# Pair rows, second attention and second feed-forward: another order of splits, turns and the last division

## The edit

In the pair stage ScalarE makes two full F32 rows in every fourth round where it made them in every second; VectorE makes the others and TensorE multiplies these as F16. In the second attention the turn of the maxima (`place_b`) goes behind the weighted sums; for the last unit VectorE divides straight from PSUM, without ScalarE's copy, and the early projection products of the two row tiles are ordered one by one around the last ones. In the second feed-forward one lower split of the `down` weights is made before the turned input and the others behind the halves, one block ahead where it was two.

```diff
--- before.py
+++ after.py
@@ -315,13 +315,12 @@
             order.append((after[part],))
         if part in idle:
             order.append(("busy", SIM_BANKS[1], idle[part]))
-    order.append(("act_row", 0, 1))
     rounds, behind = [], []
     for tile in range(NT):
         for r in range(16):
             order.append(("pair", tile, r))
-            if r % 2 and (tile, r) != (NT - 1, 15):
-                order.append(("act_row", tile + (r + 2) // 16, (r + 2) % 16))
+            if r % 4 == 1:
+                order.append(("act_row", tile, r + 2))
             if r % 2:
                 for step in behind:
                     order.append(("layer2", *step))
@@ -681,8 +680,8 @@
                 pe.wait_ge(p.pair_in_made, n + 1)
                 for which in range(2):
                     pe.wait_ge(p.mid_made, 2 * (n - 2) + which + 1)
-                    if r % 2 and g and which:
-                        pe.wait_ge(p.act_row_made, 8 * tile + r // 2 + 1)
+                    if r % 4 == 3 and g and which:
+                        pe.wait_ge(p.act_row_made, 4 * tile + r // 4 + 1)
                         for half in range(2):
                             s = nc.tensor.matmul(ps[F2 * half:F2 * half + F2, bank + which, :], p.w2_scaled[:, :],
                                                  p.pair_in[:, (4 * n + 2 + half) % N_PAIR, :], start=True, stop=True)
@@ -810,7 +809,7 @@
             dve.wait_ge(p.words_made, 2 if tile == 0 else 3)
             for g in range(2):
                 n = 32 * tile + 2 * r + g
-                for i in range(2 if r % 2 and g else 4):
+                for i in range(2 if r % 4 == 3 and g else 4):
                     dve.wait_ge(p.pair_out, 2 * (n - N_PAIR // 4) + i // 2 + 1)
                     row = tile * P + 32 * (2 * g + i // 2) + 2 * r + i % 2
                     s = nc.vector.tensor_scalar(p.pair_in[:, (4 * n + i) % N_PAIR, :],
@@ -1331,7 +1330,7 @@
 WU, WD = ND * 2 * P, D
 UP_ROOMS = (2, 3)
 AHEAD = (1, 2)
-DOWN_ROOMS, DOWN_AHEAD = (2, 3), 2
+DOWN_ROOMS, DOWN_AHEAD = (2, 3), 1
 
 
 def feed_forward_weights(k, mem):
@@ -1394,10 +1393,10 @@
     first, last = NI * call, NI * call + NI
     order = [("load", u) for u in range(first + RING, first + RING + MORE)] if call else []
     order += [("root",)] + [("norm", t) for t in range(tiles)]
+    if call:
+        order.append(("split_down", first))
     order += [("turned",)] + [("operand", f) for f in range(ND)]
     order += [("split_up", u) for u in range(first + 1, first + AHEAD[call])]
-    if call:
-        order += [("split_down", u) for u in range(first, first + DOWN_AHEAD)]
     for u in range(first, last):
         order.append(("up", u))
         if u + AHEAD[call] < last:
@@ -1695,16 +1694,16 @@
                 order.append(("place_b", 1))
             if NT * n + t and maxima:
                 order.append(maxima.pop(0))
-            if n and t == 0 and n + 1 < UNITS:
-                order.append(("place_b", n + 1))
             if t:
                 order.append(("weighted_b", n, t - 1))
             elif n:
                 order += [("weighted_b", n - 1, NT - 1), ("leave_b", n - 1)]
+            if n and t == 0 and n + 1 < UNITS:
+                order.append(("place_b", n + 1))
             if n == UNITS - 1 and t == 2:
-                order.append(("early_b", 0))
-    order += [("weighted_b", UNITS - 1, NT - 1), ("leave_b", UNITS - 1), ("early_b", 1)]
-    return order + [("project_b", t) for t in range(NO)]
+                order += [("early_b", 0, c) for c in range(UNITS - 1)]
+    order += [("weighted_b", UNITS - 1, NT - 1), ("leave_b", UNITS - 1), ("early_b", 1, 0), ("project_b", 0)]
+    return order + [("early_b", 1, c) for c in range(1, UNITS - 1)] + [("project_b", 1)]
 
 
 def attention_b(k, w, mem, order):
@@ -1861,12 +1860,11 @@
             s.then_inc(weighted_done, 1)
         elif kind == "early_b":
 
-            t, = at
+            t, c = at
             pe.wait_ge(w.proj_loaded, 16)
             pe.wait_ge(divided, NO * (UNITS - 1))
             pe.wait_ge(max_made, HU * UNITS)
-            for c in range(UNITS - 1):
-                nc.tensor.matmul(ps[:, t, :], out_t[:, c, t * P:t * P + P], w.proj[:, c, :], start=c == 0, stop=False)
+            nc.tensor.matmul(ps[:, t, :], out_t[:, c, t * P:t * P + P], w.proj[:, c, :], start=c == 0, stop=False)
         elif kind == "project_b":
             t, = at
             pe.wait_ge(divided, NO * (UNITS - 1) + t + 1)
@@ -1914,6 +1912,16 @@
                                     ALU.max).then_inc(max_made, 1)
         elif kind == "leave_b":
             n, = at
+            if n == UNITS - 1:
+                dve.wait_ge(weighted_done, NT * UNITS)
+                dve.wait_ge(divided, NO * n)
+                for t in range(NO):
+                    part, sums = slice(t * P, t * P + P), slice(OWN + t * P, OWN + t * P + P)
+                    nc.vector.reciprocal(r_sums[:, part], ps[:, OUT_BANK, sums]).then_inc(r_sums_made, 1)
+                    dve.wait_ge(r_sums_made, NO * n + t + 1)
+                    nc.vector.tensor_tensor(out_t[:, n, part], ps[:, OUT_BANK, part], r_sums[:, part],
+                                            ALU.mult).then_inc(divided, 1)
+                return
             dve.wait_ge(out_made, n + 1)
             for t in range(NO):
                 part = slice(t * P, t * P + P)
@@ -1976,12 +1984,13 @@
                                  scale=SCALE).then_inc(ex_made, 1)
         elif kind == "leave_b":
             n, = at
+            if n == UNITS - 1:
+                load_function(k, ACT.Sqrt)
+                return
             act.wait_ge(weighted_done, NT * (n + 1))
             act.wait_ge(divided, NO * n)
             nc.scalar.activation(leaving[:, :, :].rearrange("p h s -> p (h s)"), ps[:, OUT_BANK, :],
                                  ACT.Copy).then_inc(out_made, 1)
-            if n == UNITS - 1:
-                load_function(k, ACT.Sqrt)
 
     def gpsimd(kind, *at):
         if kind == "turned_b":
```

## The computation

```python
def attn_a(x):                       # heads 32, head size 2
    xn = ln(x) * gamma + beta
    h = xn @ W1.T                                        # 512 rows x 128 features
    pair = relu(h[:, :, None, :] - h[:, None, :, :] + b1)   # every row against every key
    pair = relu(pair @ W2.T + b2)                        # 128 -> 64
    sim = (pair @ W3.T)[..., 0] + b3                     # 64 -> 1, diagonal set to 0
    mask = 0 at the 51 largest of each row, -inf elsewhere
    q, k, v = split(xn @ Wqkv.T + bqkv, 3)
    return x + softmax(q @ k.T / sqrt(2) + mask) @ v @ Wout.T + bout
def attn_b(x):                       # heads 16; lam from the four lambda vectors
    q1, k1, q2, k2, v = split(x @ W_attn)
    score = softmax(scale * (q1 @ k1.T - lam * q2 @ k2.T))
    return (1 - LAMBDA_INIT) * (score @ v) @ W_proj
def ffn(x):                          # 512 -> 2 x 2048 -> 512
    gate, up = split(x @ w_gate_up.T, 2)
    return (silu(gate) * up) @ w_down.T
x = x + attn_a(ln(x)); x = x + ffn(ln(x)); x = x + attn_b(ln(x)); x = x + ffn(ln(x))
```

## Where the time went without the edit

| What | Value |
|---|---|
| Median of 3 runs | 725.48 us (725.23 to 726.31) |
| The profiled execution | 724.47 us |
| Its span on the slowest core | 723.2 us |
| Busy TensorE, VectorE, ScalarE, GpSimd | 96%, 63%, 60%, 24% |
| VectorE's pair rows (L816) | x448, mean 489 ns |
| ScalarE's full rows (L926) | x64, mean 712 ns |
| TensorE's F32 products of those rows (L687) | x128, median 591 ns |
| Second feed-forward, chain: first two `down` groups | 2.05 us, then 1.39 us |
| Second feed-forward, chain: `up` groups behind them | 3.95 us, then 2.87 us |

### One profiled run, no edit

How to read it: one execution, slowest core, us unless ns; L and a number is a source line. 1 busy time by engine, 2 the same in 40 slices (tenths; PEclk the granted TensorE clock), 3 DMA queues, 4 the chain that set the end, 5 groups by cost and what they waited for, 6 DMA issues and landing times.

```text
span 723.2 us, 11310 instructions; the slowest of 8 cores (721.7 to 723.2 us)
## 1 busy us (share of the span) xinstructions
PE 695.9 (96%) x4425; PEld 401.2 (55%) x4425; DVE 458.5 (63%) x882; ACT 431.0 (60%) x700; POOL 175.5 (24%) x117
## 2 busy tenths in 40 slices
PE   7999999999999999899999899999998999998998
PEld 3354334343343343444543358888886785458997
DVE  5968769979997987976673275322335556455333
ACT  1878888888888880566776544344332335554552
POOL 2000000000007006995000013545420510015551
PEclk9999999999999999999999999999999999999999
DMA  4041000000000000000000067422232290049400
GB/s 106 1 142 34 1 2 1 1 1 2 2 1 1 1 3 0 1 1 1 2 1 2 0 196 222 135 88 87 88 101 74 51 211 3 1 124 312 132 1 29
DMA packets 15574, 39.16 MB, mean 54 GB/s; under 512 B 3377, under 2 KB 8001, under 8 KB 15138
## 3 DMA queue, kind: packets, MB, share of 16 engines
q1 hardware_dynamic: 14946, 37.89, 18.0%
q10 hardware_dynamic: 576, 0.56, 0.3%
HBM read 32.33 MB, written 0.52 MB: 45 GB/s over the span
## 4 chain that ended last, share of the span: by engine, by line
PE 87%; DVE 6%; ACT 2%; DMA 1%; SPq 1%; issue 1%; POOL 0%; DVEq 0%; ACTq 0%
PE ps L694 21%; PE ps L1480 18%; PE ps L1490 9%; PE ps L709 8%; PE ps L1189 4%; PE ps L1155 4%; PE ps L1133 4%; PE ps L687 4%; PE ps L203 3%; PE ps L1858 2%; DVE pair_in L816 1%; PE ps L1843 1%; PE ps L1804 1%; PE ps L1817 1%; SPq L2010 1%
## 5 line engine op out<-in xcount | busy, mean ns | idle before, releaser
L816 DVE TENSOR_SCALAR pair_in<-key_words,row_words 128x512 f32<-128x512 f32 x448 | 185.0, 489 | 17.8 <-PE ps L694 16.9
L916 ACT ACTIVATE pair_mid<-ps,row_bias 128x512 f32<-128x512 f32 x224 | 147.7, 689 | 31.3 <-PE ps L694 26.7
L694 PE MATMUL ps<-pair_in,w_hi 128*64 128x512 f16 x896 | 145.2, 389 | 1.4 <-DVE pair_in L816 1.3
L694 PEld LDWEIGHTS ps<-pair_in,w_hi 128*64 128x64 f16 x896 | 50.5, 108 | 75.6 <-DVE pair_in L816 16.5
L1221 DVE TENSOR_REDUCE maxes<-ps 128x2 f32<-128x1024 f32 x64 | 74.9, 1220 | 26.0 <-PE ps L1133 26.0
L694 PE MATMUL ps<-pair_in,w_lo 128*64 128x512 f16 x448 | 87.9, 387 | 0.0
L1262 ACT ACTIVATE ex<-ps 128x512 f32<-128x512 f32 x112 | 61.3, 595 | 28.6 <-PE ps L1155 27.6
L1578 POOL TENSOR_TENSOR ffn_up_lo<-ffn_raw,ffn_up_hi 128x1024 fp32r<-128x1024 f32 x18 | 46.1, 2563 | 102.8 <-ACT ffn_up_hi L1552 102.4
L1520 DVE TENSOR_TENSOR ffn_inner<-ffn_silu,ps 128x512 f32<-128x512 f32 (+1 forms) x32 | 17.7, 553 | 70.4 <-PE ps L1480 67.9
L709 PE MATMUL ps<-pair_mid,w_slide 128*32 128x512 f32 x512 | 61.6, 598 | 0.0
L1570 ACT ACTIVATE ffn_in_hi<-ffn_inner 128x512 fp32r<-128x512 f32 (+1 forms) x32 | 16.8, 525 | 70.9 <-DVE ffn_inner L1520 70.9
(11 more groups left out here) (261 smaller groups left out, 1174.6 us busy)
## 6 DMA issues: line engine op xcount, KB each, us to landing
ffn_raw<-in_w_ffn SPq DMA_DIRECT2D x32, 768.0 KB, 5.0
stack<-qk_halves SPq DMA_DIRECT2D x16, 192.0 KB, 4.2
lam_in<-in_lambdas SPq DMA_DIRECT2D x1, 1024.0 KB, 5.8
wb_raw_k<-in_wb_qk SPq DMA_DIRECT2D x1, 1024.0 KB, 11.6
wb_raw_v<-in_wb_v SPq DMA_DIRECT2D x1, 1024.0 KB, 14.4
wb_q<-in_wb_qk SPq DMA_DIRECT2D x1, 1024.0 KB, 13.4
wb_proj<-in_wb_proj SPq DMA_DIRECT2D x1, 1024.0 KB, 16.7
stack<-qk_halves SPq DMA_DIRECT2D x8, 128.0 KB, 2.8
```

The source lines that it names most:

```text
L694: s = nc.tensor.matmul(ps[F2 * half:F2 * half + F2, bank + which, :], w_part[:, :], words.rearrange("p (s two) -> p s two", two=2)[:, :, o ...
L816: s = nc.vector.tensor_scalar(p.pair_in[:, (4 * n + i) % N_PAIR, :], p.key_words[:, :], p.row_words[:, row:row + 1], None, ALU.min)
L916: nc.scalar.activation(p.pair_mid[:, n % NG, which, :], ps[:, bank + which, :], ACT.Relu, bias=bias).then_inc(p.mid_made, 1)
```

## Forecast, written ahead of the run

TensorE was taken to bound the pair stage and nearly all the rest, with VectorE close behind in the pair stage. Gains of 1.3, 2.1 and up to 4.1 us summed to 7.5, 7.0 kept: 718.5 us, range 715.0 to 722.5.

## On the chip

Run time went down by 0.74%.

The kernel after takes 720.79 us, the one before 725.89 us on the same chip (medians of four executions each); the ratio of the times is 0.9926, with an interval of 0.9906 to 0.9947. That is 5.4 us, or 0.74%, faster; the interval is 3.8 to 6.8 us. The profiled execution took 719.87 us and has a span of 718.6 us on its slowest core, against 723.2.

The account below looks back on a forecast made before the run.

Parts of the forecast that it names:

- the three parts: Whole kernel: pair stage 1.3 us gained, second attention 2.1 gained, second feed-forward up to 4.1 gained.
- up to 4.1 gained: Second feed-forward: TensorE's 2.41 us wait before the first down group goes, and 1.7 us more if the clock stays up.
- 1.7 forecast: Second feed-forward: groups slow after the idle (3.95 us against 2.87, 2.05 against 1.39) recover 1.7 us at full clock.
- about 1.0 us: Second attention: with weighted sums ahead of the turn of the maxima, about 1.0 us comes back at each of two places.
- hardly moves: End of second attention: same five projection matmuls follow the last sums; some 0.3 us wait, first tile's addition and statistics earlier.
- the wait of 0.3 us for the first division: End of second attention: TensorE may wait some 0.3 us for the first division.
- 3.6 gained, 2.3 lost, 1.3 gained: Pair stage: 3.6 us gained by cheaper groups, about 2.3 lost in the fourth tile, net 1.3 gained.
- The gain: Pair stage: 16 of 32 full-row groups become F16 groups at 0.29 us each, 1.2 us less TensorE work per tile.
- The loss: Pair stage, fourth tile: VectorE sets the pace, four rounds needing about 15.9 us against TensorE's 14.9; about 2.3 us lost.
- The strongest other side: VectorE, saturated in three tiles, stalls TensorE 1 us per four rounds, 12 us or so, about 731 us; slower had 0.04.

## Review

### Why the prediction was right, and where its steps were off

The prediction was 718.5 us, from a sum of 7.5 us of which 7.0 were kept; measured are 720.79 us, 5.4 us less than before by the ratio of 0.9926. The direction, the parts that pay and the range of 715.0 to 722.5 were right; that two of the three parts came out almost as forecast (2.1 for the second attention, where 2.5 were gained and 0.5 lost, and 1.3 for the pair stage) was luck, as errors in them cancelled. The main cause of the outcome is the removal of two waits of TensorE: with the second feed-forward's new order alone its stage became 3.4 us shorter (721.55 to 722.73 us for the whole, against 726.43), and with the turn of the maxima moved alone the weighted sums took 32.1 us where they took 34.6 (723.21 and 723.57 us for the whole). The rest of the change nets to less than a microsecond.

**Second feed-forward: "up to 4.1 gained"; measured 3.4.** The mechanism was right in both halves. TensorE's wait before the first `down` product fell from 2.41 to 0.48 us, since VectorE no longer makes two lower splits (5.38 us) ahead of the first inner product. What is left is the low half of the inner product, which took 2.20 us beside GpSimd, and 0.43 before, when GpSimd stood idle. The Trainium skill, SBUF — State Buffer, section "Who interferes with whom", says that a VectorE instruction with two SBUF inputs contends with a GpSimd instruction that reads SBUF; the trace agrees: this one has two SBUF inputs, and the inner product just before it, with one input in PSUM, took its usual 0.42 us beside the same GpSimd instruction. The other half is the clock. Behind the wait 1.5 us came back, against 1.7 forecast: the forecast set the first `down` group after the wait against 1.39 us, what later groups take, but behind a wait it takes 1.63 us at the full clock too. That the slow groups were the clock's is shown: with ten unused matmuls put in the wait, and nothing made earlier, the stretch behind it fell from 64.2 to 62.7 us on all eight cores. The fall is not certain, though: in three runs with this wait unchanged (the new pair stage alone, three tiles of it, the new end of the attention alone) 5 of 22 cores had 62.7 us all the same. So the new order is worth 1.9 us on any core and 1.5 us more on most.

**Turn of the maxima: "about 1.0 us" at each of two places; measured 2.5 us in all.** The idle time fell from 1.32 to 0.32 us at the turn, as forecast. The size was somewhat low: ScalarE's copy of the finished sums and what follows it start earlier as well, and each place gave about 1.25 us. Which of these gave the last quarter of a microsecond was not separated.

**End of the attention: "hardly moves"; measured 0.5 us lost.** The forecast had the wait of 0.3 us for the first division, and set against it that the first row tile's addition comes earlier. This step failed: the feed-forward waits for the last product of the second row tile, and four of five products stand behind the wait (0.35 us), so that the last starts 0.46 us later. The addition of the first tile was never on the path. With this part alone the kernel took 727.16 us against 726.21 (ratio 1.0017, 1.0007 to 1.0028).

**Pair stage: "3.6 gained, 2.3 lost, 1.3 gained"; the stage did become 1.3 us shorter (252.4 to 251.1), but both terms were too large and made up for each other, by luck.** The gain: an F32 group, the products of two full rows, was priced at 0.29 us over an F16 one, 0.97 against 0.68. Measured are 0.19. The 0.97 was that of the group just ahead of the second layer and the 0.68 that of a group inside the F16 run, but the step into the second layer is 0.1 us longer than the others with either kind (0.32 against 0.22 us behind F16 products, 0.54 against 0.43 behind F32 ones), so that step is paid with either kind and does not belong in the difference.

The loss: VectorE was to set the pace through the fourth tile. A row was priced at up to 0.49 us, the mean length of its instruction, but rows in a row start 0.40 us apart, as neighbours overlap. Timeline of VectorE before (core 5), then after in the fourth tile (core 0):

```profile
130.12 5.64 DVE L816 TENSOR_SCALAR pair_in<-key_words,row_words 128x512 f32<-128x512 f32 x14
...
137.20 5.63 DVE L816 TENSOR_SCALAR pair_in<-key_words,row_words 128x512 f32<-128x512 f32 x14
```

```profile
239.89 6.42 DVE L815 TENSOR_SCALAR pair_in<-key_words,row_words 128x512 f32<-128x512 f32 x16
...
247.76 5.63 DVE L815 TENSOR_SCALAR pair_in<-key_words,row_words 128x512 f32<-128x512 f32 x14
...
254.83 6.43 DVE L815 TENSOR_SCALAR pair_in<-key_words,row_words 128x512 f32<-128x512 f32 x16
```

Four rounds now have 30 rows and two top-k steps and took VectorE 14.94 us (239.89 to 254.83), not 15.9, beside 14.95 of TensorE (7.57 + 7.38). Nor was VectorE near its limit before, when it was busy 15.06 of 15.20 us: 14 rows and a step took 7.08 us (130.12 to 137.20), so the 28 rows and two steps of four rounds 14.2; it was busy because it made rows ahead. The fourth tile does lose, but at one place: beside GpSimd's early keys rows start 0.65 us apart, there are now 16 of them before the next top-k step where there were 14 (10.64 us against 9.07), and TensorE waits once more, 1.25 us. After that it waited no more. With the change in three tiles only, the stage took 250.4 to 250.5 us; so the first three tiles give 1.9 us and the fourth takes 0.7.

**Why the whole shows 5.4 us where the stages add up to 6.7.** The two agree within the interval of 3.8 to 6.8 us, and both kernels scatter by falls of the clock that no step had. Between the pairs and the first feed-forward six of eight cores took 149.9 to 150.1 us, against 148.9 to 149.0 on seven of eight before. Core 0 has a granted clock of 0.76 and 0.81 in the two windows here, and 1.00 in both in the kernel before:

```profile
400.00:404.00 4.00, 3.62 (x12) 1.42 (x16) 0.00 (x0) 3.71 (x5) 0.00 (x0) 0.76 0.00 0
404.00:408.00 4.00, 4.00 (x32) 0.68 (x24) 0.00 (x0) 0.95 (x1) 0.00 (x0) 0.81 0.00 0
```

This is not shown to be the new pair stage's doing: with only the end of the second attention changed, which comes later, six of eight cores took 149.9 us or more there, with only the second feed-forward changed three, and with ten unused matmuls added in that feed-forward three (149.8 us or more). The start scatters as well: the slowest core of the profiled execution has the clock at 0.57 between 12 and 16 us, and starts its pair stage at 24.4 us, where the median is 22.1. The metric is the slowest core, so such 1 to 2 us count in both kernels: over 18 executions of the kernel before on another chip the slowest core lay 0.7 to 2.8 us above the median one. In the profiled executions the medians of the cores' spans fell by 6.3 us (722.8 to 716.5) and the slowest core's by 4.6.

**The strongest other side**, VectorE stalling TensorE by 1 us per four rounds for about 731 us, did not occur: in 30 us with VectorE busy 29.49 TensorE was busy 30.00, and in the second and third tile two rounds took 7.38 to 7.59 us throughout.

### What to carry to other kernels

In a kernel whose TensorE is 96% busy, the few waits at the entries of stages are worth more than cheaper matmuls: moving work that nobody needs yet behind the work that is waited for gave 3.4 and 2.5 us here, exchanging matmuls for cheaper ones in 16 groups gave 1.3. Price an instruction in a saturated stream by the distance of starts, not by its mean length, and compare groups of matmuls that stand at the same place, with the same step to what follows. An engine that is 99% busy may be working ahead; what it takes for the work of one round says whether it sets the pace. A wait before the last of several row tiles is paid in full, whatever the first gets earlier.

### What the runs showed of the hardware

- A wait of TensorE of 2.4 us cost another 1.5 us behind it, on the slowest core by a granted clock of 0.60 for four microseconds. It did so on all eight cores before, on seven and six of eight in two runs with the same wait, and on three of eight with the attention 2.5 us shorter ahead of it. What decides it is not shown. The Trainium skill, TensorE: Matmul & The Clock Gate, section "What's actually happening", says that the throttled state is the default and that activity releases the throttle; the ten filler matmuls that kept the stage at 62.7 us on all eight cores agree.
- From first-layer products (128*64) to second-layer ones (128*32) the starts lie 0.1 us further apart than inside a run: 0.32 against 0.22 us behind F16 products, 0.54 against 0.43 behind F32 ones. From F16 to F32 within the first layer, 0.22 us, no such step shows, so it goes with the layer and not with the type.
- Beside GpSimd's tensor operations VectorE's subtraction of two SBUF operands took 2.20 and 2.87 us where it takes 0.43 and 0.69 alone, while the multiplication with one operand in PSUM kept its 0.42 us. The pair rows started 0.65 us apart beside GpSimd's early keys, and 0.40 us alone.
